# Message-passing layer on one core: bfloat16 counts, and node tiles mixed on VectorE in 13 ticks

### What is the reference?

```python
h = relu(layernorm(x))
msg = relu(h[src] @ W1a.T) @ W1b.T
sums = segment_sum(msg, dst, N)
cnt = segment_sum(ones, dst, N)
agg = layer_norm(sums / maximum(cnt, 1.0), ln1_g, ln1_b)
fx = layer_norm(h + (h - agg) * w, ln2_g, ln2_b)
out = x + relu(concatenate([fx, agg], axis=1) @ W2a.T) @ W2b.T
```

### What was edited?

The product that counts a chunk (`begin_chunk`) and the one that places a batch's counts (`place`) take bfloat16 operands: for the one-hot sums and for `spot` these are the upper halves of the float32 words, read with a stride. In a node tile the product of the aggregate with a diagonal is gone. VectorE forms `(sums - mean) * by_agg` from the sums in PSUM, weighs h and adds a row `by_one` (`weigh_h`), and joins the two with the reciprocal deviation as scalar (`mix_stats`). `by_h`, `by_agg` and `by_one` are spread over the partitions by one product ahead of the loop. A node tile takes 13 ticks from one start to the next on its lane where it took 17, and its steps stand at other ticks.

```diff
-                start[t] = max(start[t], start[t - 2] + 17)
+                start[t] = max(start[t], start[t - 2] + 13)
...
-    free = [start[t] + 17 for t in range(done[NP - 1] - 2, done[NP - 1])]
+    free = [start[t] + 13 for t in range(done[NP - 1] - 2, done[NP - 1])]
...
-        free[lane[t]] = start[t] + 17
-    TICKS_ALL = start[NT - 1] + 18
+        free[lane[t]] = start[t] + 13
+    TICKS_ALL = start[NT - 1] + 14
...
-        assert before[t] is None or start[t] >= start[before[t]] + 17
+        assert before[t] is None or start[t] >= start[before[t]] + 13
...
-        nodes = sb("nodes", [P, 4 * WIDTH + 18 * D])
+        nodes = sb("nodes", [P, 4 * WIDTH + 16 * D])
...
-        xn, hn, mixed, z1, aT, z2, fT, hid, res = (lane_buffers(i) for i in range(9))
+
+        xn, hn, mixed, z1, aT, fT, hid, res = (lane_buffers(i) for i in range(8))
+        z2 = z1
...
         hot_sum = sb("hot_sum", [P, 4, WIN])
+
+        hot_sum_b = hot_sum[:, :, :].rearrange("p s w -> p (s w)").bitcast(BF16).rearrange("p (s w k) -> p s w k", s=4, k=2)
+        ones_b = sb("ones_b", [P, P], BF16)
...
-        vec2 = sb("vec2", [P, 2])
-        diag_h = sb("diag_h", [P, P])
-        diag_a = sb("diag_a", [P, P])
+
+
+        vec2 = sb("vec2", [P, 4])
+        spread3 = sb("spread3", [P, 3, P])
+        by_h, by_agg, by_one = (spread3[:, i, :] for i in range(3))
...
-        d_sum = sb("d_sum", [DCOL, 2 * D])
+        d_sum = sb("d_sum", [DCOL, D])
+
+        d_cnt = sb("d_cnt", [DCOL, D], BF16)
         spot = sb("spot", [DCOL, P])
+
+        spot_b = spot[:, :].bitcast(BF16).rearrange("p (n k) -> p n k", k=2)[:, :, 1]
...
-            pe.wait_ge(diag_set, 2)
-            nc.tensor.matmul(ps[:, 7, P:2 * P], ones[:, :], diag_h[:, :], start=True, stop=True).then_inc(w_spread, 1)
+            pe.wait_ge(diag_set, 3)
+            nc.tensor.matmul(ps[:, 7, P:4 * P], ones[:, :], spread3[:, :, :].rearrange("p k d -> p (k d)"), start=True, stop=True).then_inc(w_spread, 1)
...
-            def mix(t, q):
+            def turn_fx(t, q):
                 pe.wait_ge(u_aT, t + 1)
-                nc.tensor.matmul(pY[q], aT[q], diag_a[:, :], start=True, stop=True).then_inc(u_y, 1)
-
-            def turn_fx(t, q):
                 pe.wait_ge(u_z2, t + 1)
                 nc.tensor.transpose(pT[q], z2[q], ident[:, :]).then_inc(u_z2T, 1)
...
-                nc.tensor.matmul(psC[s % 2], ones[:, :], hot_sum[:, s % 4, :], start=True, stop=True)
+                nc.tensor.matmul(psC[s % 2], ones_b[:, :], hot_sum_b[:, s % 4, :, 1], start=True, stop=True)
...
-                nc.tensor.matmul(pD, d_sum[:, 0:D], spot[:, :], start=True, stop=True)
-                nc.tensor.matmul(pDc, d_sum[:, D:2 * D], spot[:, :], start=True, stop=True).then_inc(d_turned, 1)
+                nc.tensor.matmul(pD, d_sum[:, :], spot[:, :], start=True, stop=True)
+                nc.tensor.matmul(pDc, d_cnt[:, :], spot_b, start=True, stop=True).then_inc(d_turned, 1)
...
@@ -732,12 +740,10 @@
                         if o == 5:
                             turn_agg(t, q)
                         if o == 7:
-                            mix(t, q)
+                            turn_fx(t, q)
+                        if o == 9:
+                            hidden(t, q)
                         if o == 11:
-                            turn_fx(t, q)
-                        if o == 13:
-                            hidden(t, q)
-                        if o == 15:
                             project(t, q)
...
                     for t, o in nodes_at(p):
-                        if o == 5:
+                        if o == 2:
                             if lane[t] > 1:
                                 act.wait_ge(applied, 3 * NP)
                             node_h(t, lane[t], turn[t])
@@ -957,13 +963,13 @@
                             scale_sum(*at)
                         if o == 6:
                             scale_agg(*at)
+                        if o == 4:
+                            std_mix(*at)
+                        if o == 6:
+                            scale_mix(*at)
                         if o == 8:
-                            std_mix(*at)
+                            scale_fx(*at)
                         if o == 10:
-                            scale_mix(*at)
-                        if o == 12:
-                            scale_fx(*at)
-                        if o == 14:
                             relu_hidden(*at)
...
+            nc.vector.memset(ones_b[:, :], 1.0)
...
-                nc.vector.tensor_copy(diag_h[:, :], ps[:, 7, P:2 * P]).then_inc(diag_set, 1)
+                nc.vector.tensor_copy(spread3[:, :, :].rearrange("p k d -> p (k d)"), ps[:, 7, P:4 * P]).then_inc(diag_set, 1)
...
                 nc.vector.tensor_scalar(vec2[:, 0:1], vec[:, 2:3], 1.0, None, ALU.add).then_inc(vec_set, 1)
                 nc.vector.tensor_scalar(vec2[:, 1:2], vec[:, 2:3], -1.0, None, ALU.mult).then_inc(vec_set, 1)
                 dve.wait_ge(vec_set, 2)
-                nc.vector.tensor_scalar(diag_h[:, :], ident[:, :], vec2[:, 0:1], None, ALU.mult).then_inc(diag_set, 1)
-                nc.vector.tensor_scalar(diag_a[:, :], ident[:, :], vec2[:, 1:2], None, ALU.mult).then_inc(diag_set, 1)
+                nc.vector.tensor_scalar(vec2[:, 2:4], vec[:, 0:2], vec2[:, 1:2], None, ALU.mult).then_inc(vec_set, 1)
+                nc.vector.tensor_scalar(by_h, ident[:, :], vec2[:, 0:1], None, ALU.mult).then_inc(diag_set, 1)
+                dve.wait_ge(vec_set, 3)
+                nc.vector.tensor_scalar(by_agg, ident[:, :], vec2[:, 2:3], None, ALU.mult).then_inc(diag_set, 1)
+                nc.vector.tensor_scalar(by_one, ident[:, :], vec2[:, 3:4], None, ALU.mult).then_inc(diag_set, 1)
...
-                nc.vector.tensor_copy(d_sum[:, D:2 * D], psD[:, 3 * D:3 * D + 1].broadcast_to([DCOL, D])).then_inc(d_summed, 1)
+                nc.vector.tensor_copy(d_cnt[:, :], psD[:, 3 * D:3 * D + 1].broadcast_to([DCOL, D])).then_inc(d_summed, 1)
...
             def agg_norm(t, q, n):
+                dve.wait_ge(u_var, t + 1)
+                nc.vector.scalar_tensor_tensor(out=mixed[q], in0=pSum[q], scalar=mv2[:, q, 0:1], in1=by_agg,
+                                               op0=ALU.subtract, op1=ALU.mult).then_inc(u_part, 1)
                 dve.wait_ge(u_std, t + 1)
                 nc.vector.reciprocal(small[:, q, 4:5], small[:, q, 3:4]).then_inc(u_scale, 1)
                 dve.wait_ge(u_scale, t + 1)
@@ -1302,12 +1317,16 @@
 
             def weigh_h(t, q, n):
                 dve.wait_ge(u_h, t + 1)
-                nc.vector.tensor_tensor(hn[q], hn[q], diag_h[:, :], ALU.mult).then_inc(u_hw, 1)
+                nc.vector.tensor_tensor(hn[q], hn[q], by_h, ALU.mult).then_inc(u_hw, 1)
+                dve.wait_ge(u_hw, 2 * t + 1)
+                nc.vector.tensor_tensor(hn[q], hn[q], by_one, ALU.add).then_inc(u_hw, 1)
 
             def mix_stats(t, q, n):
-                dve.wait_ge(u_hw, t + 1)
-                dve.wait_ge(u_y, t + 1)
-                nc.vector.tensor_tensor(mixed[q], hn[q], pY[q], ALU.add).then_inc(u_mixed, 1)
+                dve.wait_ge(u_hw, 2 * t + 2)
+                dve.wait_ge(u_scale, t + 1)
+                dve.wait_ge(u_part, t + 1)
+                nc.vector.scalar_tensor_tensor(out=mixed[q], in0=mixed[q], scalar=small[:, q, 4:5], in1=hn[q],
+                                               op0=ALU.mult, op1=ALU.add).then_inc(u_mixed, 1)
                 dve.wait_ge(u_mixed, t + 1)
                 nc.vector.bn_stats(st3[:, q, :], mixed[q])
...
                                 agg_stats(*at)
                             if o == 3:
                                 agg_norm(*at)
-                            if o == 6:
+                            if o == 3:
                                 weigh_h(*at)
-                            if o == 8:
+                            if o == 4:
                                 mix_stats(*at)
-                            if o == 9:
+                            if o == 5:
                                 mix_norm(*at)
-                            if o == 16:
+                            if o == 12:
```

More of the change, by code:

```diff
@@ L164, in gnn_kernel @@
         before[t] = max((i for i in range(t) if lane[i] == lane[t]), default=None)
-        assert before[t] is None or start[t] >= start[before[t]] + 17
+        assert before[t] is None or start[t] >= start[before[t]] + 13
         assert t == 0 or start[t] > start[t - 1]
     def nodes_at(p):
-        return [(t, p - start[t]) for t in range(NT) if 0 <= p - start[t] < 18]
+        return [(t, p - start[t]) for t in range(NT) if 0 <= p - start[t] < 14]
     def sums_after(t):
@@ L337, in gnn_kernel @@
         psD = ps[0:DCOL, 4, 0:3 * D + 1]
-        pSum, pY, pOut, pT = ([ps[:, bank, a:a + P] for bank in (5, 6, 2, 3)] for a in (0, 128, 256, 384))
+        pSum, pOut, pT = ([ps[:, bank, a:a + P] for bank in (5, 6, 2, 3)] for a in (0, 256, 384))
```

(11 more changed lines are left out.)

### What did one profiled run look like?

One profiled execution on the slowest core, in us unless ns is written; L12 is line 12 of the kernel. 1 busy time (PEld: TensorE's weight loads), 2 busy tenths in 40 slices (PEclk: granted clock), 3 DMA queues, 4 the chain that ended last, 5 costly groups with the idle time before them and its releaser, 6 DMA issues.

```text
span 1550.6 us, 35594 instructions
## 1 busy us (share of the span) xinstructions
PE 1403.8 (91%) x9509; PEld 1064.4 (69%) x9509; DVE 1216.6 (78%) x4759; ACT 1070.5 (69%) x2625; POOL 1165.2 (75%) x1195
## 2 busy tenths in 40 slices
PE   3643899999999999999999999999999999999987
PEld 3632677777777677677767777677767777677655
DVE  5879788888888888788878888788878888787743
ACT  3926777777777777677767777777767777677623
POOL 7768777777777777777777777777777777777774
PEclk7965799999999999999999999999999999999995
DMA  8831122222222222222222222222222222222221
GB/s 215 221 92 43 45 56 67 63 62 61 62 64 60 63 64 63 60 64 64 62 60 63 63 62 64 56 64 64 63 59 65 62 64 63 60 64 62 62 66 40
DMA packets 97866, 107.64 MB, mean 69 GB/s; under 512 B 24710, under 2 KB 78714, under 8 KB 97674
## 3 DMA queue, kind: packets, MB, share of 16 engines
q0 software_dynamic: 37920, 77.74, 19.5%
q1 hardware_dynamic: 59754, 27.67, 6.4%
HBM read 92.50 MB, written 12.82 MB: 68 GB/s over the span
## 4 chain that ended last, share of the span: by engine, by line
POOL 57%; issue 19%; PE 13%; DVE 8%; ACT 1%; DMA 1%; DVEq 1%; SPq 0%; ACTq 0%; POOLq 0%
POOL gh L528 57%; PE ps L703 5%; PE ps L692 2%; PE ps L681 2%; PE ps L599 1%; DVE blocks L1165 1%; DVE ones_hot L1217 1%; DVE mem L1204 1%; DVE mem L1200 1%; ACT blocks L866 1%; PE ps L590 0%; DVE st L1136 0%; DVE hot_sum L1230 0%; DMA gh<-in_src_dram 0%; DVE gh L1224 0%
## 5 line engine op out<-in xcount | busy, mean ns | idle before, releaser
L528 POOL DMA_INDIRECT gh<-messages,idx x1121 | 1101.5, 983 | 346.1 <-issue 340.4
L866 ACT CAST blocks<-ps 128x396 f32 (+1 forms) x1428 | 720.7, 505 | 309.2 <-PE ps L692 215.3
L703 PE MATMUL ps<-mem,blocks 128*128 128x385 bf16 x3332 | 720.1, 327 | 0.0
L681 PEld LDWEIGHTS ps<-gh 128*128 128x128 f32 x2370 | 410.3, 196 | 116.5 <-DMA gh<-messages,idx 66.4
L692 PE MATMUL ps<-ones_hot 128*128 128x396 bf16 (+1 forms) x1428 | 439.3, 333 | 37.9 <-ACT blocks L866 20.3
L681 PE MATMUL ps<-gh 128*128 128x64 f32 x2370 | 427.0, 264 | 29.4 <-DMA gh<-messages,idx 26.8
L1217 DVE TENSOR_SCALAR ones_hot<-iota_r,key 128x396 bf16<-128x396 f16 (+1 forms) x1428 | 445.7, 331 | 0.8 <-issue 0.4
L703 PEld LDWEIGHTS ps<-mem,blocks 128*128 128x128 bf16 x3332 | 325.0, 98 | 166.7 <-issue 0.5
L692 PEld LDWEIGHTS ps<-ones_hot 128*128 128x128 bf16 x1428 | 161.1, 114 | 78.6 <-issue 35.5
L1230 DVE TENSOR_REDUCE hot_sum<-gh 128x64 f32<-128x384 f32 x215 | 160.0, 744 | 0.2
L1238 DVE TENSOR_TENSOR nodes<-nodes,ps 128x128 f32 x215 | 61.7, 287 | 104.7 <-PE ps L681 68.2
(11 more groups left out here) (199 smaller groups left out, 1566.5 us busy)
## 6 DMA issues: line engine op xcount, KB each, us to landing
gh<-messages,idx POOLq DMA_INDIRECT x1121, 3.0
nodes<-in_x_dram SPq DMA_DIRECT2D x95, 64.0 KB
out_dram<-nodes SPq DMA_DIRECT2D x95, 64.0 KB
mem<-in_x_dram SPq DMA_DIRECT2D x13, 448.0 KB
messages<-mem SPq DMA_DIRECT2D x12, 448.0 KB, 3.5
messages<-blocks SPq DMA_DIRECT2D x2, 448.0 KB, 3.0
mem<-in_x_dram,idx POOLq DMA_INDIRECT x54
gh<-in_src_dram SPq DMA_DIRECT2D x1, 768.0 KB
```

Source lines behind the costliest of these rows:

```text
L528: return nc.gpsimd.indirect_dma_start(out=gat[:, s % 4, k * D:(k + 1) * D], out_offset=None, in_=table, in_offset=bass.IndirectOffsetOnAxi ...
L681: last = nc.tensor.matmul(psS[s % 2], gat[:, s % 4, k * D:(k + 1) * D], hot[:, s % 4, k, :], start=k == 0, stop=k == n - 1)
L703: last = nc.tensor.matmul(psD, A[:, hi, 0:DCOL], parts[:, hi, 0:3 * D + 1], start=hi == 0, stop=hi == NT - 1)
L866: nc.scalar.copy(A[:, hi0:hi1, ds(at, DWIN)], psA[b % 2][:, 0:n].rearrange("p (i c) -> p i c", c=DWIN)).then_inc(taken, 1)
```

### What were the times without the change?

| | |
|---|---|
| time, median of 3 runs | 1545.25 us (1544.18 to 1547.88) |
| time of the profiled execution | 1552.69 us |
| its span | 1550.6 us |
| PE busy (matmul) | 1403.8 us, 91% |
| DVE busy | 1216.6 us, 78% |
| ACT busy | 1070.5 us, 69% |
| POOL busy | 1165.2 us, 75% |
| chain that ended last, by engine | POOL 57%; issue 19%; PE 13%; DVE 8%; ACT 1%; DMA 1% |
| granted TensorE clock, 200 to 1470 us | 1.00 |

### Faster or slower?

Slower: a run takes 3.8% more time than it did.

The changed kernel takes 1605.28 us (median of 4 runs, 1604.99 to 1606.67), beside 1546.57 us for the kernel before (median of 4 runs, 1544.18 to 1549.22): a ratio of 1.0381 (95% interval 1.0361 to 1.0401). It is slower by about 59 us, far outside the range of 1538 to 1551 us.

A forecast was written before the change was run, and what follows sets the result against it. GpSimd's gathers, 1442 us in one unbroken row, were taken to bound the kernel. 1545.25 us less 2.1 us (tail) plus 2.3 us (lengthened gathers) made about 1545 us; the likeliest case was put at 1544.5 us, range 1538 to 1551 us.

The forecast's parts named there:

- GpSimd's unbroken row: GpSimd: 1,121 gathers, 1101.5 us plus 340.4 us of issue gaps, 1442 us ending at 1531.4 us, untouched by the change.
- free lanes earlier, which nobody waits for either: Node-tile lanes: the 13 ticks free lanes earlier, but nobody waits for them, so no gain was counted.
- wait longer for the gathered tiles: TensorE, ahead of the last gather: the work it sheds is off the path and only lengthens its wait for gathers.
- The amount of work: VectorE: two more full-tile operations for each of 98 node tiles, 57 us of its time, charged only through lengthened gathers.
- Lengthened gathers: GpSimd's gathers: about 48 us lengthened, likeliest by VectorE's accesses; 5% more VectorE busy time adds 2.3 us.
- strongest way to a slower time: New VectorE operations read two SBUF tiles each, lengthening gathers 0.1 us per node tile, 9.8 us in all; about 1553 us.
- The tail: Last node tile, reciprocal to mixed tile: about 1.3 us where there were 3.4 us, 2.1 us gained.
- The counts: TensorE's count product: bfloat16 saves at most its 73.5 us, off the path because gathers bound the kernel.

### Why was the prediction wrong?

The prediction was 1544.5 us, most likely within 0.3% of the kernel before, with a range of 1538 to 1551 us. The measured time was 1605.28 us, slower by 3.8%.

**The main cause** is the place of one small ScalarE instruction. The change puts ScalarE's root of the mixed tile's variance (`std_mix`) at tick 4, the tick in which VectorE, with more to do just ahead, only makes the statistics. ScalarE works its list in order, so it stands there (68.8 us between 200 and 1480 us, before 15.5 us), and the casts that empty TensorE's two PSUM banks stand behind it. TensorE then waits for the casts (53.8 us, before 4.7 us), frees the gathers' buffers late, and GpSimd, whose gathers set the time, waits for it: 47.1 us over the span where it was 0.9 us. With not one tick or operation changed, and only the root put behind the casts and ScalarE's other steps of its tick, the kernel took 1560.49 us, 1.0072 of the kernel before beside 1.0381; with the root two ticks behind the statistics it took 1541.81 us, 0.9958. The Trainium skill, page "PSUM — Partial Sum Buffer", section "Engine vs sequencer instructions", says that the queues of ScalarE, VectorE and GpSimd are strict FIFO. By that rule a ready cast can't pass a waiting root, and this trace agrees: the root waited 1.06 us at 504.84 us, and the cast behind it began 1.4 us after its product was done.

**The step that failed** was the one that carried GpSimd's unbroken row over to the changed kernel: 1442 us of gathers and issue gaps, kept because no gather changes and TensorE's load falls. The new places of the steps had no term in the sum. The 13 ticks were read as "free lanes earlier, which nobody waits for either", and TensorE was expected to wait longer for the gathered tiles. The opposite was measured: TensorE waited 93.2 us for gathered tiles before and not at all after, and GpSimd waited for TensorE 47.1 us where it was 0.9 us. TensorE's load did fall (busy 1403.8 to 1354.7 us), but GpSimd stays unbroken only while TensorE keeps up, and that depends on when each engine is served too. That `std_mix` moved from tick 8 to tick 4, with VectorE's steps of ticks 6 and 8 drawn up to 3 and 4, was not followed through ScalarE's list to what stands behind it. In the last gather's start, 1531.37 us before and 1582.30 us after, 50.9 us of the 52.6 us between the two spans can be seen.

**The amount of work** was rightly held to be harmless by itself: with all new operations at the old ticks the kernel took 1549.59 us, 0.9979 of before. At the new ticks it is not harmless: with two of VectorE's full-tile operations left out of each node tile the ratio was 1.0117 beside 1.0381.

**Lengthened gathers.** The prediction charged 2.3 us for VectorE's new operations disturbing GpSimd, and made 0.1 us in every node tile its strongest way to a slower time. No run shows either. All gathers together took 1101.5 us before and 1105.2 us in the changed kernel. With the root two ticks later, where GpSimd waits only 2.4 us for TensorE, they took 1098.2 us, though VectorE was busy 45 us longer than before (1261.6 and 1216.6 us); with the bfloat16 counts alone on the kernel before they took 1107.5 us, with VectorE busy 1212.0 us. So the gathers' total moves by a few us whether VectorE is busier or not, and a cost of 2.3 us can't be told from that. (Of the two added operations one reads the sums in PSUM, not two SBUF tiles as the prediction had it.) The Trainium skill, page "SBUF — State Buffer", section "Who interferes with whom", says that a VectorE instruction with two SBUF inputs contends with a GpSimd instruction that reads SBUF and not with one that only writes it. The mean gather, 980 ns with the root two ticks later beside 983 ns before, does not show any such contention from the new operations.

**The tail.** The 2.1 us expected from the last node tile are there. From the end of the reciprocal to the mixed tile it was 3.41 us before; it is 1.12 us in the changed kernel (1593.46 to 1594.58 us) and 1.11 us with the root two ticks later (1533.01 to 1534.12 us). But in the changed kernel that reciprocal ends 11.2 us after the start of the last gather, where it was 7.5 us before and is 7.1 us with the root two ticks later. So from the start of the last gather to the end of the last result it is 18.0 us (1582.30 to 1600.26 us) in the changed kernel, 16.5 us before, and 13.9 us (1525.91 to 1539.81 us) with the root two ticks later. The span with the root two ticks later is 7.8 us shorter than before (1542.8 for 1550.6 us): 2.6 us of that is this tail, 3.3 us are shorter gathers, and the first gather starts 2.1 us earlier (87.34 for 89.46 us).

**The counts.** The bfloat16 counts are not the cause: alone on the kernel before they gave 1556.77 us, a ratio of 1.0026.

**What stays open.** With the casts ahead of the root 0.7% of loss is left. A gap of two ticks ahead of the mixing, with the root still in the tick of the statistics, takes away over half of the loss though ScalarE's and TensorE's waits stay long (54.8 and 65.1 us; ScalarE's in 34 pieces where there were 85). How much of that rest lies in VectorE's late one-hots (75.6 us of weight-load waits with the casts ahead of the root, 47.8 us with the root two ticks later) was not separated. With the casts ahead of the root GpSimd waited for TensorE 4.9 us more than before (5.8 us for 0.9 us), and its gathers took 7.2 us more (1108.7 for 1101.5 us); whether the chip or the kernel lengthened the gathers no run tells.

### What carries over to other kernels?

Where engines run fixed lists, an instruction's place can cost more than its duration: moving a step that waits for another engine also moves everything behind it in that list. Before closing up a schedule, ask at each step that waits who makes its input, in which tick, and what other work stands behind it; leave a tick or two between maker and taker, or put work that is ready first. Here two ticks between `mix_stats` and its root turn 1.0381 into 0.9958, with the same operations. An engine that never waits today stays so only while those that serve it keep their slack: here the 93.2 us that TensorE waited for gathers were that slack, and all of it went.

### What was not expected of the hardware?

A count product in bfloat16 takes about three quarters of one of the two passes of the float32 one. The trace has 430 records of 253 ns in the mean for the float32 count products, two for each, and 215 of 194 ns for the bfloat16 ones, so TensorE's time for them fell from 73.5 to 41.8 us. And a busier VectorE did not lengthen the gathers: their mean was 983 ns before (VectorE busy 1216.6 us), 980 ns with the root two ticks later (1261.6 us), 989 ns with the casts ahead of the root (1270.4 us), and 988 ns with the bfloat16 counts alone (1212.0 us).
